# Attention scores: six bfloat16 products in one 98-row matmul, or three float32r products in two 48-row tiles

**Profile.** How to read it: one execution, slowest core, us unless ns; L and a number is a source line. 1 busy time by engine, 2 the same in 40 slices (tenths; PEclk the granted TensorE clock), 3 DMA queues, 4 the chain that set the end, 5 groups by cost and what they waited for, 6 DMA issues and landing times.

```text
span 3929.3 us, 65464 instructions
## 1 busy us (share of the span) xinstructions
PE 3825.9 (97%) x25984; PEld 2096.2 (53%) x25984; DVE 1868.5 (48%) x5500; ACT 2511.8 (64%) x3297; POOL 494.3 (13%) x357
## 2 busy tenths in 40 slices
PE   5999999999999999999999999999999999999996
PEld 3455555555555555555555555555555555555543
DVE  3345445545445545444545445544445544445533
ACT  0666667666667666667666666666666666666671
POOL 1110111110111110111110111110111110111100
PEclk6999999999999999999999999999999999999996
DMA  2323322323322323322323232323232323232320
GB/s 80 71 52 65 72 58 66 70 58 65 71 59 64 72 58 65 69 61 62 74 58 65 67 63 60 76 59 65 65 65 59 77 59 65 62 68 58 63 36 13
DMA packets 153540, 247.04 MB, mean 63 GB/s; under 512 B 24890, under 2 KB 127592, under 8 KB 153204
## 3 DMA queue, kind: packets, MB, share of 16 engines
q1 hardware_dynamic: 153204, 242.51, 29.7%
HBM read 163.01 MB, written 80.65 MB: 62 GB/s over the span
## 4 chain that ended last, share of the span: by engine, by line
PE 96%; DVE 1%; ACT 1%; SPq 1%; issue 0%; DMA 0%; POOL 0%; POOLq 0%; ACTq 0%; DVEq 0%
PE ps_o L474 27%; PE ps_s L458 27%; PE ps_a L354 8%; PE ps_a L373 8%; PE ps_c L399 4%; PE ps_a L357 4%; PE ps_a L387 4%; PE ps_c L445 3%; PE ps_c L412 2%; PE ps_c L432 2%; PE ps_c L406 2%; PE ps_a L366 1%; PE ps_c L422 1%; PE ps_c L416 1%; PE ps_c L427 1%; PE ps_c L442 1%
## 5 line engine op out<-in xcount | busy, mean ns | idle before, releaser
L545 ACT ACTIVATE probs<-ps_s 115x808 f32<-115x808 f32 (+1 forms) x2688 | 2201.2, 841 | 1089.2 <-PE ps_s L458 1076.7
L458 PE MATMUL ps_s<-Qs,Ks 98*115 98x404 bf16 (+1 forms) x5376 | 1361.0, 346 | 13.6 <-ACT probs L545 9.1
L474 PE MATMUL ps_o<-probs,v 115*17 115x404 f32 (+1 forms) x10752 | 1174.8, 509 | 0.9 <-ACT probs L545 0.9
L458 PEld LDWEIGHTS ps_s<-Qs,Ks 98*115 98x115 bf16 (+1 forms) x5376 | 590.6, 132 | 771.1 <-issue 470.7
L474 PEld LDWEIGHTS ps_o<-probs,v 115*17 115x17 f32 (+1 forms) x10752 | 178.4, 95 | 407.1 <-issue 378.1
L354 PE MATMUL ps_a<-w_conv_sb,xa_sb 128*108 128x192 f32 (+1 forms) x1792 | 339.3, 332 | 27.1 <-DVE h L664 18.5
L354 PEld LDWEIGHTS ps_a<-w_conv_sb,xa_sb 128*108 128x108 f32 (+1 forms) x1792 | 285.9, 170 | 100.2 <-DVE h L664 62.4
L373 PE MATMUL ps_a<-xnT,w_qk_sb 96*128 96x404 f32 x768 | 314.0, 532 | 4.1 <-ACT f L562 3.5
L1001 POOL TENSOR_TENSOR parts<-r,const 128x808 bf16<-128x808 f32 x96 | 168.4, 1755 | 1181.3 <-DVE r L682 1181.3
L678 DVE CAST parts<-f 128x404 bf16<-128x404 f32 x192 | 104.2, 543 | 413.0 <-ACT f L562 413.0
L562 ACT ACTIVATE f<-ps_a,b_qk_sb 128x404 f32<-128x404 f32 x192 | 114.0, 594 | 224.4 <-PE ps_a L373 224.2
(11 more groups left out here) (119 smaller groups left out, 3479.0 us busy)
## 6 DMA issues: line engine op xcount, KB each, us to landing
scr_parts<-parts SPq DMA_DIRECT2D x96, 606.0 KB, 2.9
Qs<-scr_parts SPq DMA_DIRECT2D x576, 101.0 KB, 3.6
Ks<-scr_parts SPq DMA_DIRECT2D x576, 101.0 KB, 4.9
xa_sb<-in_x SPq DMA_DIRECT2D x32, 756.0 KB, 4.6
out<-y SPq DMA_DIRECT2D x32, 486.0 KB
xb_sb<-in_x SPq DMA_DIRECT2D x64, 189.0 KB, 5.1
out<-y SPq DMA_DIRECT2D x32, 60.8 KB
scr_shift<-in_no_shift SPq DMA_DIRECT2D x32, 37.9 KB, 2.5
```

Of the source, the lines that this page charges most:

```text
L458: last = mm(ps_s[0:rows(tile), n % 2, hf, 0:HF], Ks[:, (half + g) % 2, j, TS * tile:TS * tile + rows(tile)], Qs[:, (half + g) % 2, j, hf * ...
L474: last = mm(ps_o[32 * j:32 * j + HD + 1, hf, 0:HF], v[0:m, half, tile, 4 * g + j], probs[0:m, (half + unit) % 2, j, hf * HF:hf * HF + HF], ...
L545: nc.scalar.activation(probs[0:m, (half + unit) % 2, j].rearrange("p (a n) -> p a n", a=2), ps_s[0:m, n % 2, :, 0:HF], ACT.Exp).then_inc(s ...
```

**Old kernel.**

| | before |
|---|---|
| time, median of 3 | 3934.21 us |
| the profiled execution's own time | 3931.08 us |
| its span | 3929.3 us |
| TensorE matmuls busy | 3825.9 us (97%) |
| TensorE weight loads busy | 2096.2 us (53%) |
| VectorE busy | 1868.5 us (48%) |
| ScalarE busy | 2511.8 us (64%) |
| GpSimd busy | 494.3 us (13%) |
| mean traffic of the DMA queues | 63 GB/s |

**Task.**

```python
h = jnp.concatenate([_L0_tok_ref(x, w, b, cls_token, pos_embedding), txt], axis=1)   # (32, 807, 192)
# attention, on _layernorm(h)
qkv = (x @ qkv_w.T + qkv_b).reshape(B, N, 3, 12, 16).transpose(2, 0, 3, 1, 4)
attn = jnp.einsum('bhnd,bhmd->bhnm', q, k) * scale
attn = jax.nn.softmax(attn, axis=-1)
out = jnp.einsum('bhnm,bhmd->bhnd', attn, v)
h = h + out.transpose(0, 2, 1, 3).reshape(B, N, C) @ proj_w.T + proj_b
# experts, on _layernorm(h): 8 experts x 4 slots
logits = jnp.einsum('bmd,dnp->bmnp', Xn, sp)
D = softmax(logits, axis=1); C = softmax(logits over all slots)
X_tilde = jnp.einsum('bmd,bmnp->bnpd', Xn, D)
H = gelu(jnp.einsum('bnpd,ndh->bnph', X_tilde, W_down) + b_down)
Y = jnp.einsum('bnpd,bmnp->bmd', jnp.einsum('bnph,nhd->bnpd', H, W_up) + b_up, C)
h = h + Y
```

**Patch.** The split of q and k has two float32r parts in place of three of bfloat16, and three products (48 rows) in place of six (96). Two heads stand in the row tiles at partitions 0 and 64, and their two score matmuls write two PSUM banks; one exponential takes half of the queries of two heads. Both halves of a unit's weighted sum stand in one block. ScalarE writes the high part straight from PSUM and VectorE the rest; GpSimd no longer takes part. The tokens `h` have three buffers in place of two, and the other work has a new order over 42 slots. The bound is gathered for all images and read once, after the last; if it is over the limit, all images are run again with the shift.

```diff
-KB = 6
+KB = 3
 KR = KB * HD
 KS = KR + 2
 NG = NH // 4
 UNITS = NG * NT
 TILES = UNITS * 4
-Q_PARTS = (0, 0, 1, 1, 0, 2)
-K_PARTS = (0, 1, 0, 1, 2, 0)
+Q_PARTS = (0, 0, 1)
+K_PARTS = (0, 1, 0)
...
-        h = sb("h", [TL, 2, NT, D])
+        h = sb("h", [TL, 3, NT, D])
...
-        f = sb("f", [128, 2, NP])
-        r = sb("r", [128, 2, NP])
-        parts = sb("parts", [128, 2, 3, NP], BF16)
-
-        Qs = sb("Qs", [KS, 2, 4, NP], BF16)
-        Ks = sb("Ks", [KS, 2, 4, NP], BF16)
+        parts = sb("parts", [128, 2, 2, NP], F32R)
+
+        Qs = sb("Qs", [64 + KS, 2, 2, NP], F32R)
+        Ks = sb("Ks", [64 + KS, 2, 2, NP], F32R)
         v = sb("v", [TL, 2, NT, NH, HD + 1])
...
-        FILLS = {3: ("conv", 0), 6: ("proj", 0), 8: ("proj", 1), 9: ("conv", 1), 10: ("conv", 2), 11: ("proj", 2),
-                 12: ("conv", 3), 15: ("proj", 3), 16: ("conv", 4), 17: ("conv", 5), 20: ("conv", 6),
-                 21: ("x2T", 0), 22: ("x2T", 1), 23: ("x2T", 2), 25: ("x2T", 3), 27: ("logits", 0), 28: ("xnT", 0),
-                 29: ("logits", 1), 30: ("xnT", 1), 31: ("lT", 0), 32: ("xnT", 2), 33: ("lT", 1), 34: ("xnT", 3),
-                 36: ("qk", 0), 39: ("qk", 1), 42: ("qk", 2), 43: ("disp", 0), 45: ("qk", 3), 46: ("xt", 0),
-                 47: ("xt", 1), 49: ("qk", 4), 51: ("hidden", 0), 52: ("qk", 5), 53: ("cT", 0), 56: ("v", 0),
-                 59: ("cT", 1), 60: ("v", 1), 63: ("yt", 0), 64: ("bound", 0), 67: ("y", 0), 71: ("v", 2),
-                 72: ("y", 1), 76: ("y", 2), 79: ("v", 3), 83: ("y", 3)}
-        PREPARES = ("conv", "xnT", "qk", "v", "bound")
-        AT = {fill: quarter for quarter, fill in FILLS.items()}
-        a_order = [FILLS[q] for q in sorted(FILLS) if FILLS[q][0] in PREPARES]
-        c_order = [FILLS[q] for q in sorted(FILLS) if FILLS[q][0] not in PREPARES]
+        FILLS = {0: [("conv", 0)], 2: [("conv", 1)], 4: [("proj", 0)], 6: [("proj", 1)], 8: [("proj", 2)],
+                 9: [("proj", 3)], 10: [("conv", 2)], 12: [("conv", 3)], 13: [("x2T", 0)], 14: [("conv", 4)],
+                 15: [("x2T", 1)], 16: [("conv", 5)], 17: [("x2T", 2)], 18: [("conv", 6)], 19: [("x2T", 3)],
+                 20: [("logits", 0), ("xnT", 0)], 21: [("lT", 0), ("xnT", 1)], 22: [("logits", 1), ("xnT", 2)],
+                 23: [("lT", 1), ("xnT", 3)], 24: [("qk", 0)], 25: [("cT", 0)], 26: [("qk", 1)], 27: [("disp", 0)],
+                 28: [("qk", 2)], 29: [("xt", 0)], 30: [("qk", 3)], 31: [("xt", 1)], 32: [("qk", 4), ("hidden", 0)],
+                 33: [("cT", 1)], 34: [("qk", 5)], 35: [("yt", 0)], 36: [("v", 0)], 37: [("y", 0)],
+                 38: [("v", 1), ("y", 1)], 39: [("y", 2)], 40: [("v", 2)], 41: [("y", 3), ("v", 3)]}
+        PREPARES = ("conv", "xnT", "qk", "v")
+        AT = {fill: slot for slot, fills in FILLS.items() for fill in fills}
...
+        def images(engine, step):
+
+            for i in range(-1, B + 1):
+                step(i, i < B - 1, 0 <= i < B, i > 0, False)
+            engine.wait_ge(flag_ready, 1)
+            with engine.If(engine.value_load(flag[0:1, 0:1]) > 0):
+                for i in range(B - 1, 2 * B + 1):
+                    step(i, i < 2 * B - 1, B <= i < 2 * B, i > B, True)
...
-            def write_parts(a, half):
-                for c in range(3):
-                    if c == 0:
-
-                        sp.wait_ge(sem["group_loaded_2"], upto("group_loaded_2", a, 0))
-                    sp.wait_ge(sem["parts_ready"], upto("parts_ready", a, c + 1))
-                    sp.dma_start(scr_parts[128 * c:128 * c + 128], parts[:, (half + c) % 2])\
-                        .then_inc(sem[f"parts_written_{c}"], 16)
-
-            def load_group(g, half, signal):
+                sp.dma_start(h[TGL + 1:TL, a % 3, NT - 1, :], src[TX * (NT - 1):]).then_inc(sem["txt_loaded"], 16)
+
+            def write_parts(a, c):
+                if c == 0:
+
+                    sp.wait_ge(sem["group_loaded_2"], upto("group_loaded_2", a, 0))
+                sp.wait_ge(sem["parts_ready"], upto("parts_ready", a, 2 * c + 2))
+                sp.dma_start(scr_parts[128 * c:128 * c + 128], parts[:, (a + c) % 2].bitcast(F32))\
+                    .then_inc(sem[f"parts_written_{c}"], 16)
+
+            def load_group(g, buf, signal):
 
                 for first, dst, which in ((0, Qs, Q_PARTS), (D, Ks, K_PARTS)):
                     src = scr_parts[first:first + D].rearrange("(h d) s n -> d h s n", d=HD)
-                    for b, part in enumerate(which):
-                        sp.dma_start(dst[HD * b:HD * b + HD, half], src[:, 4 * g:4 * g + 4, part])\
-                            .then_inc(sem[signal], 16)
-
-            def load_shift(g, half):
-                sp.dma_start(Qs[KR:KS, half], scr_shift[:, 4 * g:4 * g + 4])\
-                    .then_inc(sem[f"shift_loaded_{g}"], 16)
-
-            def load_for_maxima(a, half):
+                    for r in range(2):
+                        for b, part in enumerate(which):
+                            at = 64 * r + HD * b
+                            sp.dma_start(dst[at:at + HD, buf].bitcast(F32), src[:, 4 * g + r:4 * g + 4:2, part])\
+                                .then_inc(sem[signal], 16)
+
...
-            def scores(b, unit, j, half):
+            def scores(b, unit, pair, kr):
                 g, tile = divmod(unit, NT)
-                n = 4 * unit + j
-
-                pe.wait_ge(sem["exp_done"], upto("exp_done", b, n - 1))
-                if tile == 0 and j == 0:
+                m, buf = rows(tile), (b + g) % 2
+                if tile == 0 and pair == 0:
                     pe.wait_ge(sem[f"group_loaded_{g}"], upto(f"group_loaded_{g}", b, 192))
-                    pe.wait_ge(sem[f"shift_loaded_{g}"], upto(f"shift_loaded_{g}", b, 16))
+                    if kr == KS:
+                        pe.wait_ge(ones_placed, 128)
+                        pe.wait_ge(sem[f"shift_loaded_{g}"], upto_shifted(f"shift_loaded_{g}", b, 32))
                 for hf in range(2):
-                    last = mm(ps_s[0:rows(tile), n % 2, hf, 0:HF],
-                              Ks[:, (half + g) % 2, j, TS * tile:TS * tile + rows(tile)],
-                              Qs[:, (half + g) % 2, j, hf * HF:hf * HF + HF], start=True, stop=True)
-                last.then_inc(sem["s_filled"], 1)
-
-            def weigh(b, unit, half, hf):
+
+                    pe.wait_ge(sem["exp_done"], upto("exp_done", b, 4 * unit + 2 * pair + hf - 1))
+                    for r in range(2):
+                        last = mm(ps_s[0:m, hf, r, 0:HF], Ks[64 * r:64 * r + kr, buf, pair, TS * tile:TS * tile + m],
+                                  Qs[64 * r:64 * r + kr, buf, pair, hf * HF:hf * HF + HF], start=True, stop=True,
+                                  tile_position=(64 * r, 0))
+                    last.then_inc(sem["s_filled"], 1)
+
+            def weigh(b, unit):
 
                 g, tile = divmod(unit, NT)
                 m = rows(tile)
-                if hf == 0:
-                    pe.wait_ge(sem["exp_done"], upto("exp_done", b, 4 * unit + 4))
-                    if unit == 0:
-                        pe.wait_ge(sem["a_drained"], upto("a_drained", b, a_nth["v", 3]))
-                if tile == 0:
-                    pe.wait_ge(sem["o_bcast"], upto("o_bcast", b, 2 * g - 1 + hf))
-                for j in range(4):
-                    last = mm(ps_o[32 * j:32 * j + HD + 1, hf, 0:HF], v[0:m, half, tile, 4 * g + j],
-                              probs[0:m, (half + unit) % 2, j, hf * HF:hf * HF + HF],
-                              start=(tile == 0), stop=(tile == NT - 1), tile_position=(0, 32 * j))
-                last.then_inc(sem["pv_done"], 1)
-
...
+            def step(i, prep, att, fin, shifted):
+                kr = KS if shifted else KR
+                for s in SLOT:
+                    unit, pair = divmod(s, 2)
+                    if prep and shifted and s == 2 * (UNITS - 1):
+                        maxima(i + 1)
                     if att and unit + 1 < UNITS:
-                        scores(i, unit + 1, j, parity)
-                    if prep and q == 4 * (UNITS - 1):
-                        pe.wait_ge(sem["flag_ready"], upto("flag_ready", i + 1, 1))
-                        pe.sem_inc(sem["flag_seen"], 1)
-                        with pe.If(pe.value_load(flag[0:1, 1 - parity:2 - parity]) > 0):
-                            maxima(i + 1, 1 - parity)
-                        with pe.Else():
-                            pe.sem_inc(sem["m_filled"], PER["m_filled"])
+                        scores(i, unit + 1, pair, kr)
                     if prep and unit + 1 == UNITS:
-                        scores(i + 1, 0, j, 1 - parity)
-                    if att and j in (1, 2):
-                        weigh(i, unit, parity, j - 1)
-                    if q in FILLS:
-                        if FILLS[q][0] in PREPARES:
+                        scores(i + 1, 0, pair, kr)
+                    if att and pair == 1:
```

(169 more changed lines are left out.)

348 lines of the change are left out of this document (146 added, 202 removed).

**Predicted.** It took TensorE to bound the kernel (96% of the last chain): 11 + 3 + 1 - 2 = 13 us off each of 31 to 32 images, about 410 us, giving 3525 us, 8 times in 10 between 3370 and 3850.

**Effect.** Run time went up by 5.8%.

The changed kernel takes 4170.07 us (median of 4 runs, 4146.12 to 4181.51) against 3934.32 us for the kernel before (4 runs, 3931.55 to 3946.94): ratio 1.0585, 95% interval 1.0532 to 1.0637. It is 236 us slower; the prediction was 3525 us. Ratios are formed from the faster executions of each kernel, so they can differ a little from the ratio of the medians.

A forecast was written before the change was run, and what follows sets the result against it.

The forecast's parts named there:

- 0.11 for slower: Chance of ending slower; strongest way: float32r at half speed or worse, or row tiles not overlapping; both about 4700 us.
- Less work for VectorE and GpSimd, and the third token buffer, are off the chain.: VectorE, GpSimd and the third token buffer: these changes lie off the chain, so the sum gives them no time.
- 1 for the bound: TensorE's matmuls for the bound leave the kernel: 1 us off each image.
- Scores, 11 us: Score matmuls, 29 us an image: side-by-side row tiles save up to 14 us, counted as 11 for less-hidden weight loads.
- a boundary that the prediction had booked under the weighted sum: Entering the weighted sum's column tiles costs 0.13 us, seen as two scores taking 0.48 instead of 0.35; leaving assumed equal.
- One block, 3 us: Weighted sum: one block in place of two saves 5.5 us an image, of which 3 are kept for row-tile boundaries.
- the 0.26 us a block: Weighted sum: entering and leaving the column tiles costs 0.26 us a block; 21 fewer save 5.5 us an image.
- its term for such boundaries of the row tiles: Row tiles bring their own boundaries with full-array fills, so the weighted sum's saving of 5.5 us is kept at 3.
- What is given back, 2 us an image: Slots with two 0.84 us exponentials can't be shorter than about 2.05 us; shorter slots and q/k drains lose about 2 us.

**Why the prediction was wrong.**

The prediction was 3525 us, 8 times in 10 between 3370 and 3850, with 0.11 for slower; measured were 4170 us, 6% slower than before.

**The main cause of the slowdown is a wait that the new order of the fills puts on VectorE, and that the prediction didn't see.** (Fills are the other TensorE work placed between the scores.) The first patch tile's statistics now stand in the first slot of a step, ahead of the softmax division of the last head group. They need the image's text, which SyncE issues behind twelve other loads, so it lands about 12 us into the step. VectorE stands still (328.5 us in all), and the projection behind the division makes TensorE wait 280.0 us, in the mean 9.0 us in each image. With the text loaded one step earlier and nothing else changed the kernel took 3861.3 us instead of 4170.1 (the kernel before: 3934), and the wait was 16.7 us. With the text as late as ever but the statistics behind the division it took 3916.0 us, and the wait was 6.8 us. Either cure takes TensorE's idle time from 503 us to about 240: a late text costs only where the order on VectorE puts the division behind it.

**"Less work for VectorE and GpSimd, and the third token buffer, are off the chain."** This is the step that failed: the prediction gave the buffer and the new order no cost. VectorE's busy time is off the chain (it fell from 1868.5 to 1750.6 us), but its order isn't. The third buffer let the patches and the statistics of the next image move ahead of the projection, and with them went a wait for a transfer that had not been moved. The code of the kernel after shows it, in lines that the shortened diff leaves out: statistics beside the patch tile of slot 0, the division in slots 1 to 3, the text behind `load_group` on SyncE.

**The work taken away.** The prediction took 15 us off TensorE's work in each image (11 for the scores, 3 for the weighted sum, 1 for the bound). TensorE's busy time, less what half speed cost it, fell from 3781 to 3407 us: 374 us in all, 11.7 us an image. So this part was right in kind, and the measured saving is a fifth smaller.

- *Scores, 11 us.* The two row tiles do run side by side: in the trace the two matmuls of a pair start 0.003 us apart. The Trainium skill (TensorE: Matmul & The Clock Gate, Part 3 on packing small matmuls) says that matmuls in different tiles run concurrently; the trace agrees. But a pair follows the next after 0.277 us, not after the 0.17 us that one bfloat16 matmul took. The loads of the two tiles (0.17 us each in the records) are the likely reason, since the second pair starts 0.006 us after its loads end; that float32r itself streams slower wasn't ruled out. Between other full-array work four score matmuls took 0.69 us and now take 0.56, which alone would be 5.5 us an image over 42 slots. The scores' line gained more than that: counted from each matmul's start to the next one's (half-speed time at half, between 200 and 3400 us) it takes 36.0 us an image before and 23.7 with the text early. Most of the rest is the 0.13 us by which two scores were longer beside the weighted sum (0.48 in place of 0.35 us); behind the row tiles four take 0.56 us there too. So the 11 us were met, but in part by a boundary that the prediction had booked under the weighted sum.
- *One block, 3 us.* By the same count the weighted sum went from 33.7 to 31.1 us an image. With the block alone put into the kernel before, work fell by 3.4 us an image, near the term's size after its discount (the 0.26 us a block was 0.16). But that kernel took 3949.5 us, no faster than 3935.3: 112 us came back as idle time, nearly all of it scores that wait for exponentials (9.1 us before, 117.1 after). In the changed kernel that wait is only 21.6 us, so here the term holds: splitting the block again adds 2.0 to 2.7 us of work an image.
- *What took some of it back.* All other matmuls together, the bound's 0.7 us left out, went from 47.2 to 51.6 us an image. The prediction took 2.5 us off its term for such boundaries of the row tiles with full-array work; measured are 4.4 us, and whether all of it is those boundaries was not tried apart.

**What is given back, 2 us an image.** The prediction looked for it in ScalarE's two exponentials a slot. The scores wait 21.6 us in all for them, not 60. The waits are elsewhere: besides the projection, three fills follow too close on what VectorE makes for them (the second expert product 46.4 us, q and k 40.0 us behind the transposed tokens, the first transposes 29.5 us). With them moved in the order of the fills and the text early, the kernel took 3674.6 us, 6.7% below before.

**The clock, which the sum left out.** TensorE ran 746 us at half speed in place of 157, which cost 216 us more: nearly as much as the whole slowdown. How much of it hangs on the text's wait isn't settled: with the text early the loss was 104 us smaller in the profiled execution, with the statistics moved it was as large as ever (269 us against 261). Pauses are not all of it. With the weighted sum in two blocks as in the kernel before, and the text early, the kernel took 4713.2 us, and of the 910 us that its profiled span is longer than with one block, 832 are half speed with TensorE busy and 14 idle time. With the three waits moved as well it still took 4353.9 us; there each fall of the clock came behind a pause of 0.87 us before scores that waited for an exponential, but the clock then stayed down for 37 to 82 us without any pause. Shown is that the loss there is the clock's, and that fewer pauses lessen it. What about the new scores makes the clock stay down, the two tiles at once, their 48 rows or float32r, was not tried and stays open.

So of the distance from 3525 to 4170 us, 309 us are the late text (by that run) and 187 the three other waits and their clock (3861.3 - 3674.6). Of the 150 that remain, about 100 are work (11.7 in place of 15 us an image, an estimate); the rest is idle and half-speed time beyond the 2 us an image that the sum allowed.

**What to carry to other kernels.**

When a change adds a buffer so that work can move earlier, list what that work waits for and where each engine's in-order queue has it: a wait moved ahead of something urgent costs even where the engine is half idle. Where TensorE sets the time, read its granted clock next to its idle time, and split a span into idle time, half-speed loss and work before judging any part: here a saving of 374 us of work was there, under 616 us of other things. A saving on TensorE makes every producer's lead shorter, so the distance of each piece of other work from what VectorE makes for it has to be set again: doing so took 187 us more off.

**What the runs showed of the hardware.**

- Two 48-row float32r matmuls of 404 columns in row tiles at partitions 0 and 64 start 0.003 us apart, and pairs follow each other after 0.277 us; one 98-row bfloat16 matmul of 404 columns follows another after 0.17 us.
- TensorE's clock fell to half with TensorE busy without a pause for 16 us before it. With the text early and the three waits moved, it did so 18 times between 200 and 3400 us behind at least 12 us without a pause, for 3.4 us each, every time soon after four scores and 16 matmuls of 32 columns. The Trainium skill (TensorE: Matmul & The Clock Gate, in its table of what matters for a kernel) asks that pauses between bursts be short; by that rule these stretches would not be there.
- The same matmuls in another order, a weighted sum of 1.48 us in one block or of 0.80 us in two, had 389 and 2074 us at half speed. With the bfloat16 scores the two orders had 176 and 157 us, of which 24 and none lay between 200 and 3400 us.
- Once down, the clock stayed at half for up to 82 us with TensorE busy throughout (two blocks, the waits moved).
